# Hypergraph convolution block: both halves of a split operand in one matmul, in six of eight E stages

### What is the reference?

```python
def hypergraph_conv(x, adj, W, b):
    H = (adj != 0).astype(x.dtype)               # incidence
    w = adj.reshape(N, -1)[:, :C]                # first row of adj
    xw = jnp.einsum('ncd,hd->nch', x, W)
    Dn = jnp.einsum('nce,ne->nc', H, w)          # node degree, then 1/Dn (0 where Dn <= 0)
    Be = H.sum(axis=1)                           # edge count, then 1/Be
    m = Be[:, :, None] * jnp.einsum('nce,nch->neh', H, xw)
    out = Dn[:, :, None] * jnp.einsum('nce,neh->nch', H, m)
    return out + b

h = relu(layernorm(x))
g = relu(hypergraph_conv(h, adj, W1, b1))        # 256 -> 512
g = layer_norm(g, gamma, beta)
x = x + hypergraph_conv(g, adj, W2, b2) + h      # 512 -> 256
```

### Which lines change?

In the E stages of graphs 1 to 6 (not the first and the last), the matmul takes HI and LO of xw side by side as 512 columns and writes two sums into the two halves of one bank, where before it made two matmuls of 256 columns into one sum. The two sums are then added in the drain. ScalarE scales the LO sum into the f32 ring `xf` (free at that time), VectorE scales the HI sum and adds it in `xf`, ScalarE rounds `xf` to the HI half of the edge mean, and VectorE subtracts that from `xf` for the LO half. VectorE's additions stand one tile ahead of its subtractions. Two semaphores are new.

```diff
--- before.py
+++ after.py
@@ -185,6 +185,14 @@
 
         def u_group(b, g):
             return res[:, b.slot, GT * g:GT * (g + 1), :] if b.offset < 2 else u[:, g % 2, :, :]
+
+        def side_by_side(b):
+
+            return 0 < b.offset < N - 1
+
+        def sums_of_e(b, et):
+
+            return b.count(T, et + 1) - T
 
         def counts(b, half):
             at = place("A", b, T // 2 * half)
@@ -252,6 +260,8 @@
         xw_hi = sem("xw_hi")
         xw_ready = sem("xw_ready")
         e_done = sem("e_done")
+        t2_half = sem("t2_half")
+        t2_sum = sem("t2_sum")
         t2_hi = sem("t2_hi")
         t2_ready = sem("t2_ready")
         f_done = sem("f_done")
@@ -603,6 +613,10 @@
                     for ct in range(T):
                         if et == 0:
                             pe.wait_ge(xw_ready, b.count(T, ct + 1))
+                        if side_by_side(b):
+                            last = nc.tensor.matmul(acc[:, :], inc[:, b.slot, ct, P * et:P * (et + 1)],
+                                                    xw[:, ct, :, :], start=(ct == 0), stop=(ct == T - 1))
+                            continue
                         for part in (HI, LO):
                             last = nc.tensor.matmul(acc[:, 0:DOUT], inc[:, b.slot, ct, P * et:P * (et + 1)],
                                                     xw[:, ct, part, :],
@@ -788,6 +802,20 @@
                     act.wait_ge(f_done, b.count(T, 0))
                 else:
                     act.wait_ge(b_done, b.count(4, 8))
+                if side_by_side(b):
+                    for et in range(T + 1):
+                        if et < T:
+                            act.wait_ge(e_done, b.count(T, et + 1))
+                            if et >= 2:
+                                act.wait_ge(t2_ready, b.count(T, et - 1))
+                            else:
+                                act.wait_ge(xw_ready, b.count(T, T))
+                            copy(xf[:, et % 2, :], bank("E", b, et)[:, DOUT:2 * DOUT],
+                                 scale=be[:, b.slot, et:et + 1]).then_inc(t2_half, 1)
+                        if et >= 1:
+                            act.wait_ge(t2_sum, sums_of_e(b, et - 1))
+                            copy(edge[:, et - 1, HI, :], xf[:, (et - 1) % 2, :]).then_inc(t2_hi, 1)
+                    return
                 for et in range(T):
                     act.wait_ge(e_done, b.count(T, et + 1))
                     copy(edge[:, et, HI, :], bank("E", b, et)[:, 0:DOUT], scale=be[:, b.slot, et:et + 1]).then_inc(t2_hi, 1)
@@ -1062,11 +1090,26 @@
 
             def phase_e(b, bd):
 
+                def add_halves(et):
+                    dve.wait_ge(t2_half, sums_of_e(b, et))
+                    V.scalar_tensor_tensor(out=xf[:, et % 2, :], in0=bank("E", b, et)[:, 0:DOUT],
+                                           scalar=be[:, b.slot, et:et + 1], in1=xf[:, et % 2, :],
+                                           op0=ALU.mult, op1=ALU.add).then_inc(t2_sum, 1)
+
+                if side_by_side(b):
+                    add_halves(0)
                 for et in range(T):
-                    dve.wait_ge(t2_hi, b.count(T, et + 1))
-                    V.scalar_tensor_tensor(out=edge[:, et, LO, :], in0=bank("E", b, et)[:, 0:DOUT],
-                                           scalar=be[:, b.slot, et:et + 1], in1=edge[:, et, HI, :],
-                                           op0=ALU.mult, op1=ALU.subtract).then_inc(t2_ready, 1)
+                    if side_by_side(b):
+                        if et + 1 < T:
+                            add_halves(et + 1)
+                        dve.wait_ge(t2_hi, b.count(T, et + 1))
+                        V.tensor_tensor(edge[:, et, LO, :], xf[:, et % 2, :], edge[:, et, HI, :],
+                                        ALU.subtract).then_inc(t2_ready, 1)
+                    else:
+                        dve.wait_ge(t2_hi, b.count(T, et + 1))
+                        V.scalar_tensor_tensor(out=edge[:, et, LO, :], in0=bank("E", b, et)[:, 0:DOUT],
+                                               scalar=be[:, b.slot, et:et + 1], in1=edge[:, et, HI, :],
+                                               op0=ALU.mult, op1=ALU.subtract).then_inc(t2_ready, 1)
                     ct = et + (T // 2 if b.offset == 0 else len(EARLY_DEGREES))
                     if bd is not None and ct < T:
                         degree(bd, ct)
```

### What does the profiler show before the change?

One profiled execution on the slowest core, in us unless ns is written; L12 is line 12 of the kernel. 1 busy time (PEld: TensorE's weight loads), 2 busy tenths in 40 slices (PEclk: granted clock), 3 DMA queues, 4 the chain that ended last, 5 costly groups with the idle time before them and its releaser, 6 DMA issues.

```text
span 632.3 us, 11380 instructions
## 1 busy us (share of the span) xinstructions
PE 623.0 (99%) x4478; PEld 431.4 (68%) x4478; DVE 494.9 (78%) x1189; ACT 289.2 (46%) x540; POOL 108.8 (17%) x133
## 2 busy tenths in 40 slices
PE   6999999999999999999999999999999999999998
PEld 3656678478574876648675586755858468586887
DVE  6899878996599877997779977799768997289632
ACT  4466664553536435363263542635425363225620
POOL 0114029121400304004040040401303012000000
PEclk9999999999999999999999999999999999999999
DMA  8997691059700895109941099212990149100701
GB/s 336 236 329 123 167 319 49 1 136 212 320 34 1 197 249 222 34 0 224 267 177 34 19 236 323 91 33 54 226 356 34 34 99 210 26 1 2 200 1 67
DMA packets 146212, 89.74 MB, mean 142 GB/s; under 512 B 134896, under 2 KB 135536, under 8 KB 141168
## 3 DMA queue, kind: packets, MB, share of 16 engines
q1 hardware_dynamic: 146160, 89.02, 52.7%
HBM read 47.07 MB, written 8.39 MB: 88 GB/s over the span
## 4 chain that ended last, share of the span: by engine, by line
PE 95%; DVE 2%; DMA 2%; ACT 1%; issue 0%; SPq 0%
PE acc L607 15%; PE acc L545 15%; PE acc L588 13%; PE acc L642 13%; PE acc L566 13%; PE acc L523 8%; PE acc L525 8%; PE acc L646 4%; PE acc L505 2%; PE acc L624 2%; DMA incidence_t<-incidence 1%; DMA x_in<-x 1%; ACT residual L702 1%; DVE incidence L941 0%; PE acc L484 0%; DVE h_split L932 0%
## 5 line engine op out<-in xcount | busy, mean ns | idle before, releaser
L683 ACT ACTIVATE edge_means<-acc,edge_inverse 128x256 f16<-128x256 f32 x128 | 54.7, 472 | 98.2 <-PE acc L607 55.7
L607 PE MATMUL acc<-xw_split,incidence 128*128 128x256 f16 x896 | 99.0, 273 | 0.0
L523 PE MATMUL acc<-h_split,incidence 128*128 128x257 f16 x448 | 98.6, 273 | 0.0
L525 PE MATMUL acc<-h_split,incidence 128*128 128x256 f16 x448 | 98.6, 273 | 0.0
L545 PE MATMUL acc<-incidence_t,edge_means 128*128 128x512 bf16 x448 | 97.9, 379 | 0.0
L607 PEld LDWEIGHTS acc<-xw_split,incidence 128*128 128x128 bf16 x896 | 87.5, 98 | 11.6 <-DVE xw_split L1052 0.2
L588 PE MATMUL acc<-w_split,z 128*128 128x256 f16 x768 | 85.2, 273 | 0.0
L566 PE MATMUL acc<-w_split,pt_split 128*128 128x512 f16 x384 | 84.2, 379 | 0.0
L642 PE MATMUL acc<-edge_means,incidence_t 128*128 128x512 f16 x384 | 83.9, 379 | 0.0
L588 PEld LDWEIGHTS acc<-w_split,z 128*128 128x128 f16 x768 | 75.0, 98 | 9.1
L405 POOL TENSOR_TENSOR residual<-x_in,b_row 128x256 f32<-128x256 f32 x48 | 39.8, 849 | 236.8 <-DMA out<-residual 236.8
(11 more groups left out here) (112 smaller groups left out, 743.8 us busy)
## 6 DMA issues: line engine op xcount, KB each, us to landing
adj_in<-adj SPq DMA_DIRECT2D x32, 1024.0 KB, 10.4
out<-residual SPq DMA_DIRECT2D x32, 256.0 KB, 2.4
x_in<-x SPq DMA_DIRECT2D x7, 1024.0 KB, 5.6
edge_weights<-adj SPq DMA_DIRECT2D x7, 512.0 KB, 3.5
x_in<-x SPq DMA_DIRECT2D x2, 512.0 KB, 4.5
z<-w1t SPq DMA_DIRECT2D x1, 512.0 KB, 13.4
xw_split<-w2t SPq DMA_DIRECT2D x1, 512.0 KB, 14.1
incidence_t<-incidence SPq DMA_TRANSPOSE x32, 5.2
```

What stands on the lines that cost most here:

```text
L523: nc.tensor.matmul(acc[:, 0:ONE + 1], inc[:, b.slot, ct, cols], h0[:, ct, 0:ONE + 1], start=(ct == 0), stop=False)
L525: last = nc.tensor.matmul(acc[:, 0:DIN], inc[:, b.slot, ct, cols], h0[:, ct, LO_AT:HL], start=False, stop=(ct == T - 1))
L607: last = nc.tensor.matmul(acc[:, 0:DOUT], inc[:, b.slot, ct, P * et:P * (et + 1)], xw[:, ct, part, :], start=(ct == 0 and part == HI), sto ...
L683: return nc.scalar.activation(o, i, ACT.Copy, **kw)
```

### How long did it take before?

| | |
|---|---|
| measured time, median of 3 runs | 634.27 us (634.26 to 634.93) |
| span of the profiled execution | 632.3 us |
| granted TensorE clock over the span | 1.000 (the upper level, 2.4 GHz) |
| TensorE matmul busy | 623.0 us, 99%, 4478 instructions |
| TensorE weight load busy | 431.4 us, 68% |
| VectorE busy | 494.9 us, 78%, 1189 instructions |
| ScalarE busy | 289.2 us, 46%, 540 instructions |
| GpSimd busy | 108.8 us, 17% |
| chain that ended last | PE 95%, DVE 2%, DMA 2%, ACT 1% |

### What was expected?

TensorE was taken to bound the kernel, busy 623.0 of 632.3 us. VectorE's added 3.2 us less 0.8 us slack makes 2.4 us a round, 12.0 us in sum; 634.3 + 12.0 = 646.3 us, range 641 to 650.

### Faster or slower?

Change in run time: +2.5%.

The changed kernel takes 650.23 us (median of 5 runs, 649.56 to 651.53) against 634.82 us before: a ratio of 1.0249, 95% interval 1.0238 to 1.0260, 15.4 us slower. The direction and the main mechanism, VectorE's added work, were forecast; the size, 12.0 us, was too small and the time lies just outside the range of 641 to 650 us.

The account below looks back on a forecast made before the run.

Parts of the forecast that it names:

- Matmuls pair for almost nothing: Stage E on TensorE: a pair costs 221.0 ns before and 218.5 after, saving 1.0 us over six stages of 64 pairs.
- The drains cost VectorE 0.34 us a tile, in sum 3.2 us a round: VectorE in E: the added subtraction costs 2.7 us a stage, the longer hand-over to ScalarE and back some 0.5 us.
- A waits for the incidence, at five stages: TensorE must wait for VectorE's last incidence tiles at each of five stages A that follow a changed E.
- Slack of 0.8 us taken off in each of five rounds: Between VectorE's last incidence tiles and A's weight loads: 0.55 us read, an estimated 0.8 us on average, deducted every round.
- Each round grows by 2.4 us: VectorE's round: 3.2 us added less 0.8 us slack, in sum 12.0 us; E's saving only lengthens the wait at A.
- The next round hangs on A, through its counts: VectorE can't work ahead: its next round needs that A, through its counts, the last transposes and the load of x.
- ScalarE has idle time for its second instruction: Drains of E: ScalarE's second instruction fits into its idle time; no cost of its own was given.

### Why was the prediction right on the direction and wrong on the size?

**What made the kernel 15.4 us slower.** The main cause is VectorE's added time in six E stages (E gives the second edge means; the change adds one VectorE subtraction of 0.34 us to each of its eight tiles). VectorE, the Sync queue with its transposes and the load of x form a closed round. Call the part from the first statistic of x to the last incidence tile the stretch, and the part from there to the next x statistic the rest. VectorE's unhindered stretch was 46.33 us and became 49.16 us, 2.83 us more. Before the change an unhindered round of VectorE's took 75.9 us on average (46.33 and 29.54), only 0.6 us less than TensorE's own 76.5 us, and VectorE waited out the difference: the mean stretch was 46.86 us. After it VectorE's round is 80.0 us (49.16 and 30.84), and five stages A, which need the whole incidence, wait for its last tiles, 11.8 us in the profile. Adding only a spare 0.34 us subtraction per tile to the kernel before, with matmuls and drains as they were, made it 13.1 us slower. The wide matmuls alone, with the old drain, made no difference clear of noise (633.99 us, 0.4 us less).

Means over the rounds of each profile, in us, and what they come to against before:

| kernel | stretch | rest | five stretches | profiled execution | measured time |
|---|---|---|---|---|---|
| before | 46.86 | 29.54 | | | |
| before, two degrees moved to D | 46.54 | 29.88 | -1.6 | +0.5 | 0.0 |
| wide matmuls alone, old drain | 46.39 | 30.14 | -2.3 | -0.3 | -0.4 |
| changed, two degrees moved to D | 47.81 | 30.27 | +4.8 | +7.1 | +9.3 |
| before, with a spare subtraction | 48.98 | 29.90 | +10.6 | +13.3 | +13.1 |
| changed, subtraction on GpSimd | 49.05 | 29.93 | +10.9 | +13.9 | +14.3 |
| changed | 49.16 | 30.84 | +11.5 | +17.3 | +15.4 |

In the first three TensorE sets the period in most rounds, and a shorter rest is waited out in the stretch. In the others VectorE's round sets it, and the time goes with the stretch.

**Matmuls pair for almost nothing (forecast: 1.0 us in all): right.** The prediction said that half as many matmuls of twice the width save about 2.5 ns a pair. Stage E on TensorE went from 13.97 to 13.81 us in the timeline, 0.16 us, or 1.0 us in six stages. The trace has 13.81 us / 64 = 215.8 ns for 512 columns and 13.97 us / 128 = 109.1 ns for 256, so that a pair costs 2.5 ns more than one wide matmul. The Trainium skill, page TensorE: Matmul & The Clock Gate, section Back-to-back issue gap, gives N / 2.4 + 2.5 ns for the gap of an isolated matmul of N columns at the upper clock, and the trace agrees with that formula at both widths. For a stream of weight loads and matmuls the same section gives about 131 ns at 512 columns; this stream took 215.8 ns, and the measurement decides.

**The drains cost VectorE 0.34 us a tile, in sum 3.2 us a round: right in kind, 0.4 us too much.** A tile went from 1.54 to 1.88 us as forecast. The hand-over over ScalarE was put at 0.5 us and was mostly hidden behind the degrees; the unhindered stretch grew by 2.83 us.

**A waits for the incidence, at five stages: right.** The five waits are in the profile, 0.9 to 3.7 us long.

**Slack of 0.8 us taken off in each of five rounds: about the right size, for a wrong reason.** The prediction read 0.55 us between one last incidence tile and the weight loads of stage A, and put the average at 0.8 us because the later graphs looked looser. They are not: the five gaps before are 0.55, 0.55, 0.55, 0.20 and 0.27 us. Such a gap can also be used up only once: the first A began 2.4 us later where its incidence came 2.9 us later. What comes off in every round is the time for which VectorE's stretch waited for TensorE before, 46.86 - 46.33 = 0.53 us. So 2.83 - 0.53 = 2.30 us a round was left of the stretch's growth, where the prediction had 3.2 - 0.8 = 2.4 us. That the two come so near is luck, as the two terms were off by 0.4 and 0.3 us.

**"Each round grows by 2.4 us": the step that failed.** The sum grew a round by VectorE's added time less the slack, and by nothing else. It put the other half of the round, from the last incidence tile over the z halves, the transposes and the load of x to the next x statistic, at no growth and gave no reason. In the profiles this rest took 29.54 us before and 30.84 us after, 1.3 us more in each of four rounds, 5.2 us. Against the forecast of 12.0 us the profiled execution has 11.5 us in the stretches, 5.2 us in the rests and 0.6 us outside the rounds, 17.3 us. At the median, 15.4 us over before, the rests would hold an estimated 3.3 us, if the other two are as in the profile.

What lengthened the rest is only partly known. In its first turn x was issued 24.0 us after the last incidence tile instead of 23.4 us, and landed 6.2 instead of 5.5 us after its issue. Two stages A ran partly at the lower clock, 15.71 and 16.87 us instead of 14.03 us, after TensorE had idled 2.9 and 3.7 us, and VectorE waited 0.96 and 1.91 us for their first counts. Part of it is spread: in two kernels that took no longer than before (the wide matmuls alone, and two degrees moved in the kernel before) the rest was 30.14 and 29.88 us, 0.6 and 0.3 us over before. Outside the rounds, the last stage D waited 1.0 us for its z. How the 2.3 us by which the change costs more than the spare subtraction divide among these is not settled. The changed kernel's five runs show 649.6 us at a mean clock of 0.997 and 651.0 to 651.5 us at 0.992, which puts the clock at an estimated 1 to 3 us; but with the spare subtraction the mean clock was 0.994 to 0.997 too, so only a part of that can be in the 2.3 us.

**"The next round hangs on A, through its counts": mostly wrong.** The prediction named the counts, the transposes and the load of x together. With x loaded 8 us earlier in the queue, VectorE's waits for x vanished and the time fell by 5.2 us to 645.05 us; in the changed kernel VectorE waited for A's first counts only in the two rounds whose A was slowed by the clock (0.96 and 1.91 us). Pulling x ahead did not bring the kernel back to 634 us. TensorE then idled 0.7 to 1.5 us a round at stage B, which needs the incidence transposes that were now behind x; that they are the reason is inferred.

**ScalarE has idle time for its second instruction: right, with a limit.** With VectorE's work kept, ScalarE's share was hidden. With two degrees moved away, VectorE waited 0.60 us for it at a late tile and the stretch gained only 1.35 us of the 2.3 us that two degrees of 1.14 us hold. That kernel still took 643.7 us.

### What carries over to other kernels?

Trading matmul instructions for drain instructions is a loss where the draining engine's round is as long as TensorE's, even if that engine shows 78% busy and TensorE never waits: follow it from one load to the next, over several rounds, and compare the two periods (here 75.9 and 76.5 us). A gap seen at one hand-over is deducted once; what the engine waits for TensorE in each round (here 0.5 us of 46.9) is deducted every round. And give the transposes and loads that close the round a term of their own: here they came to 1.3 us a round. Putting two equal halves side by side into one matmul saves a few ns a pair, and pays only if adding the two sums costs nothing on the engine whose round sets the period.

### What did the runs show of the hardware?

- A subtraction on GpSimd (128x256, f32 and f16 in, 0.67 us) stretched the VectorE instruction beside it that reads two SBUF tensors, a node degree: 1.70 us where GpSimd began 0.05 us before it, and 1.29 us as a rule, where the two overlapped by 0.2 us, against 1.22 us. Where the degree began 0.28 us ahead of the subtraction, it took 1.21 us and the subtraction 1.46 us. The Trainium skill, page SBUF — State Buffer, section SBUF: two separate sides, says that such a VectorE instruction and a GpSimd one that reads SBUF exclude each other on a shared port pair, and that the one that starts first keeps it; in the two long overlaps the trace agrees, as the one that began second was the longer, and in the short ones the degree lost less (0.07 us) than the overlap. The subtractions and degrees, from the kernel with the subtraction on GpSimd:

```profile
177.09 1.21 DVE L986 SCALAR_TENSOR_TENSOR junk<-incidence,edge_weights 128x1024 f32<-128x1024 bf16 x1
177.37 1.46 POOL L444 TENSOR_TENSOR edge_means<-xw_ring,edge_means 128x256 f16<-128x256 f32 x1 [2.20 <-ACT edge_means L705]
...
181.40 0.67 POOL L444 TENSOR_TENSOR edge_means<-xw_ring,edge_means 128x256 f16<-128x256 f32 x1 [0.95 <-ACT edge_means L705]
...
181.86 1.29 DVE L986 SCALAR_TENSOR_TENSOR junk<-incidence,edge_weights 128x1024 f32<-128x1024 bf16 x1
```

- TensorE's granted clock fell after some waits of 2.2 to 3.7 us and not after others. Columns of the windows below are the length of the window, TensorE busy us (count), granted clock, DMA share and GB/s; the kernel is the changed one, around its second and fourth waiting A.

```profile
290.00:294.00 4.00, 4.00 (x26) 0.62 0.34 104
...
449.50:454.00 4.50, 4.50 (x23) 0.50 0.70 173
```

TensorE had idled 2.9 and 3.7 us there. After idles of 2.3, 2.0 and 0.9 us in the same execution the clock stayed at 1.00, the upper level of 2.4 GHz; 0.50 is the lower, 1.2 GHz. With the spare subtraction an A was slowed as well (15.71 us instead of 14.03), after 2.2 us of idle time, while in the same execution the A behind 2.4 us of idle time was not. So the length of the wait alone does not tell.
